# Keys of the second attention restacked through DRAM, its sums turned to query rows

## What was changed

`k1` and the values get four buffers instead of three, and the key and value projections run three batches ahead instead of two. The twelve small transfers and the mask row of a batch's keys become one store of both halves to a DRAM image `kall_d` that holds the constant rows already, and two loads from it; the projection's columns are permuted so that the store is regular. The sums are copied out of PSUM whole, once by ScalarE and once by VectorE, and turned by TensorE so that queries are rows; VectorE inverts one column for each head, multiplies, and TensorE turns the result back. These transposes go through the same two pairs of banks as the maxima, by a table `RING`. GpSimd keeps only the context's low half. The high half of the queries is stacked from ScalarE's queue, and the output weights come in one transfer.

```diff
+N_SET, N_IMAGE, N_SLOT, N_KEPT = 11, 13, 6, 4
...
 def keys1(b):                                    # the DMA queue
-    if b >= 3:
-        sp.wait_ge(s_full, (b - 2) * NG)
     sp.wait_ge(k_low, b + 1)
-    for g in range(NG):
-        for to, h in ((KHI, 0), (KLO, 1), (KHI2, 0)):
-            sp.dma_start(k1[b % 3][to:to + HD, g, 0:SK], kst[b % 2][h][HD * g:HD * (g + 1)]).then_inc(k_loaded[b % 2], 16)
-    sp.dma_start(k1[b % 3][AT_MASK:AT_MASK + 1, :, 0:SK], kmask_d[b:b + 1].rearrange("b (g s) -> b g s", g=NG)).then_inc(k_loaded[b % 2], 16)
+    sp.dma_start(kall_d[b, KLO:AT_MASK].rearrange("(x c) n -> x (c n)", x=2).rearrange("x (p s) -> p x s", s=SK), kst[b % 2]).then_inc(k_stored, 16)
+    if b >= N_KEPT:
+        sp.wait_ge(s_full, (b - N_KEPT + 1) * NG)
+    sp.wait_ge(k_stored, 16 * (b + 1))
+    sp.dma_start(k1[b % N_KEPT][KLO:AUG, :, 0:SK], kall_d[b, KLO:AUG].rearrange("r (g s) -> r g s", g=NG)).then_inc(k_loaded[b % N_KEPT], 16)
+    sp.dma_start(k1[b % N_KEPT][KHI:KHI + HD, :, 0:SK], kall_d[b, KHI2:AT_MASK].rearrange("r (g s) -> r g s", g=NG)).then_inc(k_loaded[b % N_KEPT], 16)
...
 for b in range(B):                               # the DMA queue
-    if b + 2 < B:
-        keys1(b + 2)
-    context1(b + 4)
     if b + 1 < B:
         maxima(b + 1)
+    context1(b + 5)
+    if b + 3 < B:
+        keys1(b + 3)
...
-def inverse(b):                                  # VectorE
-    dve.wait_ge(d_read, 2 * b + 2)
-    nc.vector.reciprocal(o_den, o_den).then_inc(o_inverse, 1)
+def quotient1(b):
+    dve.wait_ge(o_full, b + 1)
+    for q in range(2):
...
+        nc.vector.reciprocal(inverse, src[:, :, :, HD * (1 - q):HD * (1 - q) + 1]...)
+    for q in range(2):
...
+        ins = nc.vector.tensor_tensor(norm[b % 2][...], src[:, :, :, HD * q:HD * (q + 1)], inverse..., ALU.mult)
+        ins.then_inc(o_read, 1)
...
+def turn_sums(b):                                # TensorE
+    ring("o", b)
+    for q in range(2):
+        pe.wait_ge(o_copied[q], b + 1)
+        for j in range(4):
+            ins = nc.tensor.transpose(psum[0:S, ring_bank("o", b) + q, j * P:(j + 1) * P], oT[q][:, j * S:(j + 1) * S], ident[:])
+    ins.then_inc(o_full, 1)
+
+def turn_back(b):
+    ring("c", b)
+    pe.wait_ge(o_read, 2 * b + 2)
+    for k in range(KC):
+        ins = nc.tensor.transpose(psum[:, ring_bank("c", b), k * S:(k + 1) * S], norm[b % 2][0:S, k * P:(k + 1) * P], ident[0:S, 0:S])
+    ins.then_inc(c_full, 1)
...
 scores(b, 0)                                     # TensorE, one batch
 if after:
     largest(b + 1, AHEAD)
-if later:
-    keys1(b + 2)
+if b:
+    weigh(b - 1, 0)
 if after:
     largest(b + 1, AHEAD + 1)
 scores(b, 1)
 if after:
     largest(b + 1, AHEAD + 2)
 if b:
-    weigh(b - 1, 0)
+    weigh(b - 1, 1)
 if after:
     maxima(b + 1)
 scores(b, 2)
 if later:
     largest(b + 2, 0)
-if b:
-    weigh(b - 1, 1)
+if b + 3 < B:
+    keys1(b + 3)
+scores(b, 3)
 if later:
     largest(b + 2, 1)
-scores(b, 3)
+if b:
+    turn_sums(b - 1)
 if later:
     largest(b + 2, 2)
-    values1(b + 2)
-    for i in range(3, AHEAD):
-        largest(b + 2, i)
+if b + 3 < B:
+    values1(b + 3)
+if later:
+    largest(b + 2, 3)
+if b:
+    turn_back(b - 1)
+if later:
+    largest(b + 2, 4)
```

More of the change, by code:

```diff
@@ L103 @@
 GROUP_AT = (0, 2, 1, 3)
-N_SET, N_IMAGE, N_SLOT = 9, 12, 6
-AHEAD, UNITS1, N_KEY = 5, NPAIR + 1, 3 * NG + 1
+AHEAD = 5
+RING = [("m", 0, i) for i in range(NPAIR)] + [("t", 0, 0)] + [("m", 1, i) for i in range(AHEAD)]
+for _b in range(B):
+    _next, _later, _last = ([_b + n] if 0 <= _b + n < B else [] for n in (1, 2, -1))
+    RING += [("m", n, i) for n in _next for i in range(AHEAD, NPAIR)] + [("t", n, 0) for n in _next]
+    RING += [("m", n, i) for n in _later for i in range(2)] + [("o", n, 0) for n in _last]
+    RING += [("m", n, i) for n in _later for i in range(2, AHEAD - 1)] + [("c", n, 0) for n in _last]
+    RING += [("m", n, AHEAD - 1) for n in _later]
+RING += [("o", B - 1, 0), ("c", B - 1, 0)]
+RING_AT = {unit: n for n, unit in enumerate(RING)}
+N_SET, N_IMAGE, N_SLOT, N_KEPT = 11, 13, 6, 4
 STORED = 3
@@ L259, in build @@
         used[0] = shared_end + CT
-        k1 = [carve(NG * SKP // 2, F16, "p (g s) -> p g s", g=NG) for _ in range(3)]
+        k1 = [carve(NG * SKP // 2, F16, "p (g s) -> p g s", g=NG) for _ in range(N_KEPT)]
         negm = [carve(NH, F32) for _ in range(2)]
@@ L264, in build @@
         qst_at = work_words - 4 * QW
-        assert used[0] + 3 * 12 * S <= qst_at
+        assert used[0] + 2 * 12 * S <= qst_at
         PT = [carve(3 * 4 * S, F32, "p (t j s) -> p t j s", t=3, j=4) for _ in range(N_SLOT - 1)]
-        PT.append(wproj[:, 0:3 * 4 * S].rearrange("p (t j s) -> p t j s", t=3, j=4))
-        o_sum, o_den = (wproj[:, 12 * S + 4 * S * i:12 * S + 4 * S * (i + 1)] for i in range(2))
+        PT.insert(2, wproj[:, 0:3 * 4 * S].rearrange("p (t j s) -> p t j s", t=3, j=4))
+        oT = [wproj[:, 12 * S + 4 * S * i:12 * S + 4 * S * (i + 1)] for i in range(2)]
         assert used[0] <= work_words and 20 * S <= KC * D
@@ L275, in build @@
         wk1 = [wproj[:, KC * D + h * KC * P:KC * D + (h + 1) * KC * P].bitcast(F16).rearrange("p (k n) -> p k n", k=KC) for h in range(2)]
-        V1, VKS = 3 * NG * 2 * HD, KC * D + 2 * KC * P
-        v1 = [wproj[:, VKS + i * V1:VKS + (i + 1) * V1].rearrange("p (t g c) -> p t g c", t=3, g=NG) for i in range(3)]
-        v1c = [v.rearrange("p t g c -> p t (g c)") for v in v1]
+        VB = 6 * HD
+        V1, VKS = 3 * VB, KC * D + 2 * KC * P
+        v1 = [wproj[:, VKS + i * V1:VKS + (i + 1) * V1].rearrange("p (t c) -> p t c", t=3) for i in range(N_KEPT)]
         KST = (SK + 1) // 2
-        kst = [[wproj[:, VKS + 3 * V1 + (2 * i + h) * KST:VKS + 3 * V1 + (2 * i + h + 1) * KST].bitcast(F16)[:, 0:SK]
-                for h in range(2)] for i in range(2)]
-        assert VKS + 3 * V1 + 4 * KST <= 3 * KC * D
+        kst = [wproj[:, VKS + N_KEPT * V1 + 2 * i * KST:VKS + N_KEPT * V1 + 2 * (i + 1) * KST].bitcast(F16)
+               .rearrange("p (h s) -> p h s", h=2)[:, :, 0:SK] for i in range(2)]
+        assert VKS + N_KEPT * V1 + 4 * KST <= 3 * KC * D
         mask_u8 = topi[0:B].rearrange("p t e -> p (t e)").bitcast(U8)[:, 0:SK]
@@ L396, in build @@
         k_full, k_hi, k_low, k_mask = sem("k_full"), sem("k_hi"), sem("k_low"), sem("k_mask")
-        k_loaded = [sem(f"k_loaded{i}") for i in range(2)]
+        k_stored = sem("k_stored")
+        k_loaded = [sem(f"k_loaded{i}") for i in range(N_KEPT)]
         v_full, v_ready = sem("v_full"), sem("v_ready")
@@ L402, in build @@
         s_full, exp_done, pv_full = sem("s_full"), sem("exp_done"), sem("pv_full")
-        o_read, d_read = sem("o_read"), sem("d_read")
-        o_inverse, o_scaled, o_low = sem("o_inverse"), sem("o_scaled"), sem("o_low")
+        o_copied = [sem(f"o_copied{i}") for i in range(2)]
+        o_full, o_read, o_ready = sem("o_full"), sem("o_read"), sem("o_ready")
+        c_full, c_low = sem("c_full"), sem("c_low")
         x_ready = sem("x_ready")
@@ L567, in images @@
                                      a["q_aug"][h, r:r + 1].unsqueeze(2).to_broadcast([1, NH, B, S])).then_inc(images_stored, 16)
-                        sp.dma_start(kaug_d[at - AT_POS:at - AT_POS + 1].rearrange("r (g s) -> r g s", g=NG), a["k_aug"][r:r + 1]).then_inc(images_stored, 16)
-                sp.dma_start(kaug_d[AT_MAX - AT_POS:AUG - AT_POS].rearrange("r (g s) -> r g s", g=NG),
-                             const16[64:66, 0:SK].unsqueeze(1).to_broadcast([2, NG, SK])).then_inc(images_stored, 16)
+                        sp.dma_start(kall_d[:, at].rearrange("b (g s) -> b g s", g=NG), a["k_aug"][r:r + 1].to_broadcast([B, NG, SK])).then_inc(images_stored, 16)
+                for h in range(2):
+                    sp.dma_start(kall_d[:, AT_MAX + h].rearrange("b (g s) -> b g s", g=NG),
+                                 const16[64:64 + B, 0:SK].unsqueeze(1).to_broadcast([B, NG, SK])).then_inc(images_stored, 16)
                 sp.wait_ge(k_mask, 1)
-                sp.dma_start(kmask_d.rearrange("b (g s) -> b g s", g=NG), mask_far.unsqueeze(1).to_broadcast([B, NG, SK])).then_inc(images_stored, 16)
+                sp.dma_start(kall_d[:, AT_MASK].rearrange("b (g s) -> b g s", g=NG), mask_far.unsqueeze(1).to_broadcast([B, NG, SK])).then_inc(images_stored, 16)
                 sp.wait_ge(any_max, 1)
@@ L660, in queries1 @@
                     for r in range(4):
-                        for to, h in ((KHI, 0), (KLO, 0), (KHI2, 1)):
+                        for to, h in ((KLO, 0), (KHI2, 1)):
                             sp.dma_start(Q1[to:to + HD, :, c * CW:(c + 1) * CW].rearrange("p (m r) t -> p m r t", r=4)[:, :, r, :],
@@ L690, in _ @@
                 keys1(1)
+                context1(3)
                 queries1(1)
-                context1(3)
+                keys1(2)
+                context1(4)
                 queries1(2)
+                maxima(0)
                 queries1(3)
-                maxima(0)
```

(155 more changed lines are left out.)

101 lines of the change are left out of this document (60 added, 41 removed).

## What the kernel has to compute

```python
Q = (query @ Wq).reshape(b, q_len, G, Hpg, dh)
K = (key @ Wk).reshape(b, kv_len, G, dh)
V = (value @ Wv).reshape(b, kv_len, G, dh)
Q = Q / math.sqrt(dh)
scores = jnp.einsum('bqghd,bkgd->bghqk', Q, K)
scores = scores + m * rel[None, None, None]
scores = jnp.where(mask[:, None, None, None, :], scores, neg)
w = jax.nn.softmax(scores, axis=-1)
out = jnp.einsum('bghqk,bkgd->bqghd', w, V)
return out.reshape(b, q_len, G * Hpg * dh) @ Wo
```

## Where the time went without the edit

| what | value |
|---|---|
| median of three runs | 2028.08 us |
| profiled execution, its own time | 2030.81 us |
| its span | 2029.0 us |
| TensorE (PE) busy, whole span | 1782.4 us, 88% |
| VectorE (DVE) busy | 1128.3 us, 56% |
| ScalarE (ACT) busy | 765.3 us, 38% |
| GpSimd (POOL) busy | 374.7 us, 18% |

### Its profile

The page is one execution under the profiler, slowest core; times in us unless marked ns, Lnnn a source line. Parts: engine busy times, 40 slices in busy tenths (PEclk is TensorE's granted clock), DMA queues, the critical chain, the costliest instruction groups (busy, mean ns, idle before and its releaser), DMA issues. The chain is left out here.

```text
span 2029.0 us, 34749 instructions
## 1 busy us (share of the span) xinstructions
PE 1782.4 (88%) x13883; PEld 1124.3 (55%) x13883; DVE 1128.3 (56%) x1854; ACT 765.3 (38%) x1189; POOL 374.7 (18%) x376
## 2 busy tenths in 40 slices
PE   2989999998999999999998666666677999999999
PEld 1456666665557777754455333333333556777764
DVE  5645555554566666635545445444454666666655
ACT  3422212211416666631134233333333424666641
POOL 0011111111412222113101111111101412122134
PEclk9999999998999999999999878888888999999999
DMA  5010010012126676633122411111101125676644
GB/s 185 1 45 31 31 46 31 31 25 68 48 109 212 252 258 253 220 109 111 40 58 58 107 45 51 41 37 35 41 7 61 52 110 173 242 249 252 248 128 138
DMA packets 74460, 214.88 MB, mean 106 GB/s; under 512 B 19134, under 2 KB 36702, under 8 KB 68318
## 3 DMA queue, kind: packets, MB, share of 16 engines
q1 hardware_dynamic: 49588, 156.45, 22.4%
q0 software_dynamic: 10560, 34.61, 6.0%
q10 hardware_dynamic: 14192, 22.11, 2.9%
HBM read 172.41 MB, written 31.49 MB: 100 GB/s over the span
## 5 line engine op out<-in xcount | busy, mean ns | idle before, releaser
L1821 PE MATMUL psum<-big,work 128*128 128x256 f16 (+1 forms) x2880 | 322.6, 273 | 4.3 <-DVE big L1677 4.3
L1821 PEld LDWEIGHTS psum<-big,work 128*128 128x128 f16 (+1 forms) x2880 | 293.7, 106 | 36.2 <-DVE big L1677 4.7
L1821 PE MATMUL psum<-nT_hi,work 128*128 128x400 f16 (+1 forms) x1088 | 212.2, 337 | 0.4 <-issue 0.4
L2102 PE MATMUL psum<-work,big 128*128 128x512 f16 (+1 forms) x720 | 169.4, 379 | 14.0 <-DVE big L1684 14.0
L1821 PE MATMUL psum<-work,wproj 128*128 128x361 f16 x960 | 170.5, 336 | 5.6 <-issue 5.3
L2193 PE MATMUL psum<-work,big 103*100 103x361 f16 x256 | 72.3, 371 | 114.8 <-issue 92.8
L1747 DVE TENSOR_REDUCE work<-psum 100x2 f32<-100x722 f32 x128 | 109.9, 903 | 104.7 <-PE psum L2193 103.7
L1821 PE MATMUL psum<-wproj,work 128*128 128x512 f16 (+3 forms) x1152 | 163.0, 301 | 0.2
L1821 PEld LDWEIGHTS psum<-nT_hi,work 128*128 128x128 f16 (+1 forms) x1088 | 110.4, 102 | 78.2 <-issue 6.4
L2058 PE MATMUL psum<-work,big 128*128 128x512 f16 (+3 forms) x663 | 148.3, 382 | 5.2 <-DVE x L1644 4.5
L1671 DVE SCALAR_TENSOR_TENSOR work<-work 128x1408 f16<-128x1408 f32 (+1 forms) x60 | 99.9, 1665 | 90.3 <-ACT work L1021 90.2
(11 more groups left out here) (199 smaller groups left out, 2767.4 us busy)
## 6 DMA issues: line engine op xcount, KB each, us to landing
wproj<-in_w_expert SPq DMA_DIRECT2D x20, 2176.0 KB, 8.2
work<-in_w_expert SPq DMA_DIRECT2D x20, 2176.0 KB, 8.1
work<-in_ctxT SPq DMA_DIRECT2D x32, 722.0 KB, 4.2
ys_d<-big ACTq DMA_DIRECT2D x40, 512.0 KB, 2.8
xn_d<-norm SPq DMA_DIRECT2D x26, 256.0 KB, 2.0
big<-in_w_attn SPq DMA_DIRECT2D x5, 1024.0 KB, 13.9
big<-work SPq DMA_DIRECT2D x48, 100.0 KB, 2.3
work<-wproj SPq DMA_DIRECT2D x192, 22.6 KB
```

What stands on the lines that cost most here:

```text
L1821: ins = nc.tensor.matmul(dst, stationary(sh, k), moving(mh, k), start=n == 0, stop=n == total - 1)
L2102: ins = nc.tensor.matmul(psum[:, 4 + q, :], hg[sh][0:mn, m, q * P:(q + 1) * P], w[mh][0:mn, 2 * GN + m * D:2 * GN + (m + 1) * D], start=n ...
```

## On the chip

The edit saved 2.8% of the run time.

The changed kernel takes 1972.28 us (median of four runs, 1969.94 to 1972.72), against 2028.62 us for the kernel before beside it. The ratio is 0.9723, with a 95% interval of 0.9707 to 0.974: 56 us less. The span of its profiled execution is 1970.9 us.

What follows compares the result with a forecast made beforehand. The prediction took TensorE to be short of keys in the second attention and to be the limit after the change. Its sum was 2028 - 91 (key waits) + 48 (transposes) - 35 (clock) = 1950 us, range 1918 to 1990.

Steps and rivals of the forecast that it cites:

- TensorE waits for the key transfers, and the lead removes the wait: Second attention: TensorE stands 6.4 to 7.4 us a batch for twelve key transfers; three, issued one batch earlier, end it.
- All 14 such waits were to go, 91 us: Second attention: all 14 waits of TensorE for keys vanish, 14 x 6.5 = 91 us off the path.
- Twelve new transposes a batch add 48 us: TensorE, second attention: twelve new fp32 transposes a batch at 0.25 us each over 16 batches add 48 us.
- The 21.1 us of waits for the maxima's reductions stay: Second attention: TensorE's 21.1 us of waits for the maxima's reductions stay about as they are.
- the rival of about 2045 us: TensorE waits for VectorE at every ring unit, maxima come late: 6 us a batch return; slower by over 0.3% had 0.05.
- Its other half, a queue that is held up: Part of the 2045 us rival: the queue stops for the stored keys and brings the maxima late.
- The reciprocals, the split copies and GpSimd's part leave and were counted at nothing: Second attention: 2.65 us reciprocals, partition-shifted copies and GpSimd's chain part leave; not ahead of TensorE, so counted as nothing.
- The clock, 35 us taken back because the stalls go: Second attention: TensorE runs slow behind each stall; without stalls some 2.2 us a batch return, about 35 us.

## Looking back

### Why the prediction was right in its range and wrong in several steps

The prediction was 1950 us with a range of 1918 to 1990; measured were 1972.3 us, 56 us less than before where 78 were forecast. The main cause of the measured outcome: projecting and sending the keys one batch earlier, with a better order of TensorE's products, is worth far more than 56 us, and one load of 71 rows gives more than half of it back. That load moves about 20 GB/s at a queue share of 7.3% of 16 DMA engines, where one engine would be 6.25%. With it cut into 64 and 7 rows and nothing else altered the kernel took 1888.8 us, 140 us less than before, so the load costs 84 us; cut into 67 and 4 rows the kernel took 1959.8 us.

**TensorE waits for the key transfers, and the lead removes the wait: right as a mechanism.** With the old way of the keys put back (twelve small transfers and one mask row, no trip through DRAM) and the lead kept, the kernel took 1895.8 us and had none of the waits that the kernel before shows 14 times, 92.8 us. With those transfers also held back to their old moment it took 1957.2 us, with 43.9 us of waits.

**All 14 such waits were to go, 91 us: this step failed.** In the changed kernel 45.6 of 92.8 us stayed, so 47 us went. The prediction counted issues (three instead of twelve), took almost a whole batch between the key projection and its first use for enough, and did not ask how long one transfer runs. The 71-row load takes about 10 us for 205 KB, and in the batch looked at the product that needs the keys starts 13.4 us behind its issue; with the load cut at 64 rows, the bytes of all 103 rows are in within 2.1 us, at up to 356 GB/s. That is the behaviour which the Trainium skill describes ("DMA: Bandwidth & Descriptors", section "Why a DMA increments its semaphore by 16 and not by 1"): a transfer goes to the largest number of engines, up to 16, that divides its slowest dimension on both sides. By that rule 71 and 67 rows go to one engine, 64 and 32 rows to sixteen; the rates and both cuts agree.

**Twelve new transposes a batch add 48 us: the size was off.** The one transpose a batch that was there takes 253 ns alone, but the eight and the four new ones of a batch overlap and take 1.16 and 0.51 us together, 1.7 us a batch or 27 us in all.

**The 21.1 us of waits for the maxima's reductions stay: wrong.** They fell to 10.9 us, although the two pairs of banks carry transposes too. So the rival of about 2045 us, in which TensorE waits for VectorE at every unit of the ring, did not come either. Its other half, a queue that is held up, did come, but behind the 71-row load.

**The reciprocals, the split copies and GpSimd's part leave and were counted at nothing: open.** With the small transfers late and the value products in the old order the kernel was still 33 us faster than before, after paying for the transposes. But the keys were still projected a batch earlier there, and TensorE's waits for them were 60.1 instead of 92.8 us. How much of the 33 us is the sums is not shown.

**The order of the value products: not in the sum.** Moving the second block ahead of the product that needs new keys fills the wait with work; putting both blocks back to their old places cost 37 us in the kernel with small, late transfers.

**The stretch before the loop: not seen at all.** The first score product starts 24.9 us later than before. ScalarE, and VectorE behind it, wait there for a context transfer, and the queue issues that transfer only behind the small key load, whose own issue lasts 9.5 us behind the 71-row load; with the load cut into 64 and 7 rows the first score product is 2.8 us later than before.

**The clock, 35 us taken back because the stalls go: the size came out, the reason only in part.** Between the first and the last score product the same 360 value products kept TensorE busy for 131.4 us before and 98.0 us in the changed kernel, 33 us less. The largest of the four groups that these sums are made of (count, busy us and mean ns of one), before and after:

```profile
L2231 PE MATMUL psum<-work,wproj 128*64 128x400 f32 x200 | 65.4, 685 | 3.3 <-issue 1.7 <-DVE wproj L1763 1.3
```

```profile
L2287 PE MATMUL psum<-work,wproj 128*64 128x400 f32 x200 | 48.2, 527 | 0.1
```

The stalls did not go, though: 45.6 us of them are left. The value products got faster because the new order puts both blocks ahead of the stall, where twelve take 2.24 us. With the value products put back to their old places and the transfers late, the block behind the stall took 3.92 us again. What stands behind the stall in the changed kernel is the key projection: its twelve products took 3.83 us in the batch looked at, and 2.03 us where no stall lay ahead of them. The granted clock rose all the same. Windows of 60 us inside the second attention have 0.74 to 0.83 in the kernel before and 0.83 to 0.94 in the changed one. With the load cut into 64 and 7 rows two windows have 1.00 (2.4 GHz), with 56 and 57 of 60 us busy. The windows (PE, PEld, DVE, ACT, POOL busy with counts, PEclk, DMA share, GB/s) of the kernel with the cut load:

```profile
1220.00:1280.00 60.00, 56.35 (x442) 34.76 (x438) 36.99 (x67) 33.48 (x48) 11.70 (x4) 1.00 0.27 80
1280.00:1340.00 60.00, 57.01 (x433) 34.57 (x434) 38.14 (x67) 33.56 (x44) 11.69 (x4) 1.00 0.25 71
```

of the changed kernel:

```profile
1280.00:1340.00 60.00, 48.32 (x344) 28.27 (x342) 30.17 (x52) 26.18 (x37) 8.76 (x3) 0.94 0.20 62
```

and of the kernel before:

```profile
1340.00:1400.00 60.00, 39.78 (x217) 19.25 (x218) 26.37 (x33) 19.78 (x28) 9.78 (x6) 0.76 0.16 49
```

So the total came near the forecast because errors met, which is luck. The forecast had 44 us too much for the keys and had not seen 25 us ahead of the loop; on the other side it had 21 us too much for the transposes, and 10 us less of the maxima's waits and 6 us behind the loop came unforeseen. That makes 1982 us against 1972 measured; the last 10 us were not placed. The order's 37 us do not stand beside these terms: they are part of the waits that went and of the faster value products.

| kernel | us | less than the kernel before beside it |
|---|---|---|
| old order of value products, transfers late, small transfers | 1997.5 | 33 |
| new order, transfers late, small transfers | 1957.2 | 70 |
| new order, transfers early, small transfers | 1895.8 | 133 |
| new order, transfers early, through DRAM, 71-row load (the change) | 1972.3 | 56 |
| the same with 67 and 4 rows | 1959.8 | 68 |
| the same with 64 and 7 rows | 1888.8 | 140 |

### What to carry to other kernels

Before fewer transfers are taken for faster ones, work out how long each runs: look at the rate and the queue's share of the engines, and cut a load so that its row count can be shared out. Keys or other operands that a queue needs 10 us to bring cost TensorE no wait here once they started a batch ahead, whether in three loads or in thirteen. Where they must be late, put the work that does not need them between the request and the first use.

### What the runs showed of the hardware that was not expected

- A single transfer can hold its queue's next issue. The next issue took 7.0 to 9.5 us behind the 71-row load (it was a load of 32 rows), 6.3 to 7.4 us behind 67 rows (a load of 4) and 0.81 to 0.90 us behind 64 rows (a load of 7). What the queue issues later comes later too, as the context ahead of the loop did.
- Reads of rows of 722 bytes from DRAM by what looks like one engine run at 19 to 24 GB/s, 169 packets in 6 us, 36 ns each; with the load cut at 64 rows, packets of the same size reach 356 GB/s in a slice.
- A DRAM round trip of the keys is cheap beside that. The store landed in a median of 2.5 us in the changed kernel, and the kernel that goes through DRAM with 64 and 7 rows is 7 us faster than the one that moves the keys from SBUF to SBUF.
